# Attention units in pairs, over four row strips and four column strips

## The diff under test

The eight units of an image are taken in pairs. `scores(u)` of the pair's two units now goes through all four strips in turn, each into its own bank (0 to 3), for group 0 and then for group 1; a unit is now group `head(n, h)[0]` over two of the strips. It waits until the exponentials of both units of the pair before are done. The value products of a pair also run over all four column strips, for which the flipped weights of two units are kept (one tile more, in space of `WC` or `WAB`). The jobs of the two units, the flips of the second one, and VectorE's steps are put in another order. The load of the first half of the feed-forward's down weights, whose space that tile uses in layer 3, goes behind the layer's last projection.

```diff
-        PT = SC[:, 2048:3072].rearrange("p (s h j n) -> p s h j n", s=2, h=2, j=2)
+        PT = {l: [half.rearrange("p (s h j n) -> p s h j n", s=2, h=2, j=2) for half in (SC[:, 2048:3072], other)]
+              for l, other in ((2, WC[:, 0:1024]), (3, WAB[:, 2 * HALF - 1024:2 * HALF]))}
...
-            sp.wait_ge(exp_[2]["du"], HEAD + 2 * last)
-            sp.dma_start(f_w2[0], a["fw2"][0:F3 // 2, :].rearrange("(k p) n -> p k n", p=P)).then_inc(ld_f, 16)
...
             sp.wait_ge(att["y"], HEAD + 2 * 2 * B)
             sp.dma_start(f_w1[:, KC - 1, :], up[KC - 1]).then_inc(ld_f, 16)
+            sp.dma_start(f_w2[0], a["fw2"][0:F3 // 2, :].rearrange("(k p) n -> p k n", p=P)).then_inc(ld_f, 16)
...
                 def scores(u):
...
                     if u >= 2:
-                        pe.wait_ge(s["e"], HEAD + u - 1)
+                        pe.wait_ge(s["e"], HEAD + u)
                     w = P * keys(causal_, t)
                     if causal_:
-                        for r in range(2):
-                            nc.tensor.matmul(two_banks(n)[:, 2 * r:2 * r + 2, P * t:P * t + P], identb[:, :],
+                        for q in range(HPG):
+                            nc.tensor.matmul(two_banks(q // 2)[:, q % 2 * 2:q % 2 * 2 + 2, P * t:P * t + P], identb[:, :],
                                              causalb[:, :].unsqueeze(1).to_broadcast([P, 2, P]), start=True, stop=False, skip_group_check=True)
                     for h in range(2):
-                        for r in range(2):
-                            g, q = head(n, 2 * r + h)
+                        for q in range(HPG):
+                            g = head(n, h)[0]
                             rows = slice(HD * q, HD * q + HD)
-                            last = nc.tensor.matmul(two_banks(n)[:, 2 * r + h, 0:w], qT[b % 2][rows, g, P * t:P * t + P],
+                            last = nc.tensor.matmul(two_banks(q // 2)[:, q % 2 * 2 + h, 0:w], qT[b % 2][rows, g, P * t:P * t + P],
                                                     kT[b % 2][rows, g, 0:w], start=not causal_, stop=True, skip_group_check=causal_)
-                    last.then_inc(s["s"], 1)
+                            if h and q % 2:
+                                last.then_inc(s["s"], 1)
...
                     for f in range(2):
-                        pe.wait_ge(s["pt"], HEAD + 2 * u + f + 1)
+                        pe.wait_ge(s["pt"], HEAD + 2 * u + f + 3)
                         for j in range(keys(causal_, t)):
-                            for hh in range(2):
-                                group, q = head(n, 2 * hh + f)
+                            for q in range(HPG):
+                                group = head(n, f)[0]
                                 c = HD * (HPG * group + q)
                                 last = nc.tensor.matmul(PS[HD * q:HD * q + HD, 6, P * group:P * group + P], V[b % 2][:, j, c:c + HD],
-                                                        PT[:, f, hh, j, :], start=j == 0, stop=j == keys(causal_, t) - 1,
+                                                        PT[l][q // 2][:, f, q % 2, j, :], start=j == 0, stop=j == keys(causal_, t) - 1,
                                                         tile_position=(0, HD * q))
-                    if g == NG - 1:
+                    if g == NG - 2:
                         last.then_inc(s["ctx"], 1)
...
-                scores(UNITS * b0 + 1)
-                for u in range(UNITS * b0, end):
+                for u in range(UNITS * b0, end, 2):
                     b, n = u // UNITS, u % UNITS
                     flips(u)
                     if u + 2 < end:
                         scores(u + 2)
                     job(b, n)
+                    flips(u + 1)
+                    job_after(b, n)
+                    job(b, n + 1)
                     mixes(u)
-                    job_after(b, n)
+                    job_after(b, n + 1)
...
                 values_out(b0, 0, 4)
                 tops(UNITS * b0)
-                values_out(b0, 1, 5)
                 tops(UNITS * b0 + 1)
                 weights(UNITS * b0)
-                for u in range(UNITS * b0, end):
+                values_out(b0, 1, 5)
+                for u in range(UNITS * b0, end, 2):
                     b, n = u // UNITS, u % UNITS
-                    if u + 1 < end:
-                        weights(u + 1)
+                    weights(u + 1)
...
                     if u + 2 < end:
                         tops(u + 2)
+                        tops(u + 3)
                     rest(b, n)
+                    if u + 2 < end:
+                        weights(u + 2)
+                    rest(b, n + 1)
```

More of the change, by code:

```diff
@@ L439, in _ @@
                 sp.dma_start(w_3[n], a[w].rearrange("(k p) n -> p k n", p=P)).then_inc(ld_a3, 16)
-            last = table(sp, tiles, 0, NT2, 1)
             load_back(2)
-            sp.wait_ge(exp_[2]["du"], HEAD + 2 * last)
-            sp.dma_start(f_w2[0], a["fw2"][0:F3 // 2, :].rearrange("(k p) n -> p k n", p=P)).then_inc(ld_f, 16)
             up = a["fw1"].rearrange("(k p) n -> k p n", p=P)
@@ L1089, in flipped @@
                         src = PS[:, 4 + f, :].rearrange("p (h j n) -> p h j n", h=2, j=2)
-                        nc.scalar.activation(PT[:, f, :, 0:w, :], src[:, :, 0:w, :], ACT.Copy).then_inc(s["pt"], 1)
+                        nc.scalar.activation(PT[l][u % 2][:, f, :, 0:w, :], src[:, :, 0:w, :], ACT.Copy).then_inc(s["pt"], 1)
                 def context_high(b, t):
```

## What the kernel has to compute

```python
def attention(x, Wq, Wk, Wv, Wo):             # layer 2: biases, no mask; layer 3: causal
    q, k, v = heads(x @ Wq), heads(x @ Wk), heads(x @ Wv)        # 4 images, 256 tokens, 16 heads of 32
    scores = jnp.einsum('bhqd,bhkd->bhqk', q, k)
    scores = jnp.where(causal, scores, -jnp.inf)                 # layer 3 only
    w = jax.nn.softmax(scores / jnp.sqrt(HD), axis=-1)
    ctx = jnp.einsum('bhqk,bhkd->bhqd', w, v)
    return merge(ctx) @ Wo
```

## Baseline

| | |
|---|---|
| time, median of 3 | 1958.44 us (1956.66 to 1958.95) |
| profiled execution: time, span | 1957.29 us, 1955.5 us |
| TensorE matmuls busy | 1769.0 us (90%) |
| TensorE weight loads busy | 1465.5 us (75%) |
| VectorE, ScalarE busy | 993.3 us (51%), 755.2 us (39%) |
| score matmuls (L736) | 512 records, 216.1 to 1183.7 us |
| value matmuls (L766) | 896 records, 229.0 to 1192.3 us |

### Its profile

One profiled execution on the slowest core, in us unless ns is written; L12 is line 12 of the kernel. 1 busy time (PEld: TensorE's weight loads), 2 busy tenths in 40 slices (PEclk: granted clock), 3 DMA queues, 4 the chain that ended last, 5 costly groups with the idle time before them and its releaser, 6 DMA issues.

```text
span 1955.5 us, 32499 instructions
## 1 busy us (share of the span) xinstructions
PE 1769.0 (90%) x9980; PEld 1465.5 (75%) x9981; DVE 993.3 (51%) x1841; ACT 755.2 (39%) x1587; POOL 350.0 (18%) x418
## 2 busy tenths in 40 slices
PE   8998899979989999999589996899899898999982
PEld 3898777758768888888467774688688787898871
DVE  2233555565644435454465556434463635455665
ACT  1230355543233324343345454444343234344451
POOL 0030100000221212232221104000000342344430
PEclk9999899989999999999789996899999999999995
DMA  6000000120033344445600020000400015445566
GB/s 239 0 0 0 1 1 1 66 76 1 1 118 142 150 161 160 161 150 198 226 7 1 1 108 22 1 1 1 189 32 1 0 21 171 161 165 192 198 211 226
DMA packets 75416, 174.14 MB, mean 89 GB/s; under 512 B 16288, under 2 KB 22592, under 8 KB 69696
## 3 DMA queue, kind: packets, MB, share of 16 engines
q1 hardware_dynamic: 64064, 141.45, 20.1%
q0 software_dynamic: 11264, 31.53, 4.7%
HBM read 150.87 MB, written 22.08 MB: 88 GB/s over the span
## 4 chain that ended last, share of the span: by engine, by line
PE 77%; DVE 12%; ACT 4%; DMA 3%; issue 2%; POOL 1%; DVEq 0%; SPq 0%; ACTq 0%; POOLq 0%
PE PS L610 25%; PE PS L948 18%; PE PS L968 9%; PE PS L910 9%; PE PS L614 6%; PE PS L668 6%; PE PS L736 2%; PE PS L766 2%; DVE R L1369 2%; ACT SC L1081 2%; DVE mx L1429 1%; DVE SC L1440 1%; DVE SC L1517 1%; PE PS L622 1%; DVE XL L1524 1%
## 5 line engine op out<-in xcount | busy, mean ns | idle before, releaser
L948 PE MATMUL PS<-WE,XE 128*128 128x512 f32 (+1 forms) x1944 | 398.5, 363 | 8.6 <-DVE WE L1712 7.3
L948 PEld LDWEIGHTS PS<-WE,XE 128*128 128x128 f32 x1944 | 341.0, 190 | 50.2 <-issue 9.0
L610 PE MATMUL PS<-XH,GU 128*128 128x512 f32 x864 | 280.2, 393 | 14.1 <-DVE XL L1524 9.6
L614 PE MATMUL PS<-CST,SC 128*128 128x128 f32 (+2 forms) x1149 | 179.1, 292 | 76.5 <-DVE SC L1404 26.7
L614 PEld LDWEIGHTS PS<-CST,SC 128*128 128x128 f32 (+2 forms) x1149 | 141.2, 149 | 114.5 <-issue 39.3
L968 PE MATMUL PS<-WE,XE 128*128 128x512 f32 (+1 forms) x855 | 215.2, 403 | 11.8 <-DVE WE L1712 6.7
L1712 DVE TENSOR_TENSOR WE<-WC,WE 128x704 fp32r<-128x704 f32 (+2 forms) x144 | 191.4, 1369 | 64.6 <-ACT WE L1203 42.0
L910 PE MATMUL PS<-DN,HID 128*128 128x512 f32 x840 | 202.3, 390 | 3.4 <-DVE HID L1696 3.2
L610 PEld LDWEIGHTS PS<-XH,GU 128*128 128x128 f32 x864 | 163.8, 190 | 50.0 <-DVE XL L1524 9.9
L968 PEld LDWEIGHTS PS<-WE,XE 128*128 128x128 f32 (+1 forms) x855 | 158.6, 191 | 45.5 <-DVE WE L1712 7.5
L910 PEld LDWEIGHTS PS<-DN,HID 128*128 128x128 f32 x840 | 157.3, 188 | 37.5 <-DVE HID L1696 5.0
(11 more groups left out here) (213 smaller groups left out, 2353.2 us busy)
## 6 DMA issues: line engine op xcount, KB each, us to landing
WC<-in_e_gu SPq DMA_DIRECT2D x16, 2048.0 KB, 8.4
WC<-in_e_gu SPq DMA_DIRECT2D x32, 704.0 KB, 4.2
WC<-in_e_d SPq DMA_DIRECT2D x16, 1024.0 KB, 7.2
WC<-in_e_d SPq DMA_DIRECT2D x16, 512.0 KB, 4.0
WAB<-ytok SPq DMA_DIRECT2D x8, 1024.0 KB, 12.3
WAB<-in_s_w SPq DMA_DIRECT2D x1, 5632.0 KB, 15.9
WAB<-in_base_gu SPq DMA_DIRECT2D x4, 1024.0 KB, 6.1
xrows<-SC SPq DMA_DIRECT2D x16, 256.0 KB, 2.5
```

The source lines that it names most:

```text
L610: last = nc.tensor.matmul(out, lhsT, rhs, start=n == 0, stop=n == len(pairs) - 1)
L614: return nc.tensor.transpose(out, src, ident if ident_ is None else ident_)
L948: last = nc.tensor.matmul(PS[:, 2 * blk + part, 0:bw], lhsT, rhs, start=k == 0 and m == 0, stop=k == KC - 1 and m == 2)
```

## On the chip

The edit saved 1.1% of the run time.

The changed kernel takes 1937.18 us (median of 4 runs, 1936.06 to 1937.91), the kernel before 1958.7 us in the same comparison. The ratio is 0.9893, with a 95% interval of 0.9881 to 0.9906: 21.5 us, or 1.1%, faster. The profiled execution has a span of 1936.1 us (1955.5 before).

What follows compares the result with a forecast made beforehand. TensorE was taken to bound the kernel where the change acts. Saving 35 us beside the next image's maps and 4 in the last images, less 12 for new waits, gave -27 us: 1931 us, range 1910 to 1957.

Steps and rivals of the forecast that it cites:

- 35 us saved beside the next image's maps: Three of four images per layer: 36 wide units times 0.85 and 12 narrow ones times 0.4 make 35 us.
- TensorE bounds the stretch, so what it saves is saved: First attention layer: TensorE busy 47.28 of 48 us, so its savings shorten the span unless a new wait replaces them.
- Score records at half the time: Scores at 256 keys: four strips in four banks take 66 ns a record instead of 133, saving 0.5 us a unit.
- Value records: Value products: 62 ns a record, 31 at best over four column strips; 0.35 us a unit estimated saved.
- Narrow units: Units of 128 keys: save about half of what wide ones do, counted as 0.4 us each for 12 units.
- New waits: Job 0, projection and job 1 stand closer in two units: 2 us lost in each of six images, 12 us.
- Last images: Each layer's last image, held by the chain through reduction, exponentials and weights: 4 us saved in all.
- The load of the feed-forward's first down weights: Feed-forward weights loaded later have the whole normalization to land in: cost zero.
- The way to the other side: Loads or issue already set 133 and 62 ns, so only new waits remain: 1968 us; slower given 0.12.

## Review

### Why the prediction was right, and which of its terms were off

The time, 1937.18 us, fell in the range of 1910 to 1957 us and 6 us above the predicted 1931. The direction and the mechanism held. The sum was 35 us saved beside the next image's maps, less 12 for new waits, plus 4 in the last images, which makes 27. Measured on the same stretches it is 44 less 26 plus 3, which makes 21. Two terms were mis-sized, in opposite ways, and that the total came near is in part luck: with 35 saved and 26 lost, only 12 us would have been left.

The main cause of the gain is that scores and value products of two units run over four strips at once. In the changed kernel 16 score records take 1.07 us where 8 took 1.06, and 32 value records 1.01 us where 16 took 1.00. When the strips were held apart by a wait, with everything else of the change kept, the kernel took 1983.2 us, 46 more; an estimated 12 of these are the wait's own. With the value products alone held apart it took 1964.1 us.

- "TensorE bounds the stretch, so what it saves is saved": right at the start and less so with every microsecond saved. It was busy 188 of 200 us in layer 2's attention and is busy 159 of 182 now; in layer 3's it was busy 180 of 199 and is busy 157 of 196.
- Score records at half the time: predicted 66 ns instead of 133, measured 67. Right.
- Value records: 0.35 us a unit was predicted, for fear that loads or issue set the pace; measured 0.49 (62 to 32 ns). Narrow units, those with 128 keys, were given 0.4 us and saved 0.6. By the measured paces the three images that run beside maps save 36 x 1.02 + 12 x 0.6 = 44 us in the two layers, where 35 were predicted; with the last images it is 59.
- New waits: 12 us were charged, 2 for each of six images, for job 0, projection and job 1, which now stand close together. This is the step that failed. The first three images of each layer, up to the first flips of the last, took 159.2 and 160.0 us before and 143.2 and 157.8 after, so 18 of the 44 us came through and 26 were lost. TensorE's waits in these stretches grew from 17.3 to 40.9 us, which is 23.5 of the 26. The wait that was foreseen came as foreseen in two images of layer 2 (1.98 + 0.83 us an image, 0.7 before); in layer 3 it was mostly there before (2.42 us, and 2.55 + 0.83 now). Not foreseen were the waits for the exponentials of the pair's second unit, which ScalarE does behind the next image's columns (6.8 us in layer 3, none before), and for the queries, which VectorE gives out behind the next statistics (5.5 us, 1.8 before). The first flips of layer 3, behind two reductions now, wait 5.3 us instead of 4.0.
- The slower clock was not in the sum. Over both attentions 59 us were saved by pace, the waits grew by 31 (30.9 to 61.6) and 21 were seen, which leaves 7. TensorE's busy time fell by 52 us and not by 59, so the 7 us are matmuls that took longer. By the granted clock of the two attentions, twice the share below 1 times their lengths, TensorE spent an estimated 36 us at the lower of its two levels before and 61 after. No run changed the clock alone.
- Last images: 4 us were charged as a gain, for stretches that the chain through reduction, exponentials and weights holds. Measured are 2.2 and 0.8 us, together 3, of the 15 that the paces save there. Right in size and in reason: the loop of the pair is closed by the other engines, as the timeline of the changed kernel shows:

```profile
369.43 1.09 PE L613 MATMUL PS<-CST,SC 128*128 128x128 f32 x8
370.87 1.22 DVE L1433 TENSOR_REDUCE mx<-PS 128x4 f32<-128x1024 f32 x1
371.00 0.47 ACT L1085 ACTIVATE SC<-PS,nm 128x256 f32<-128x256 f32 x1 [1.89 <-DVE nm L1434]
372.81 1.09 ACT L1094 ACTIVATE WC<-PS 128x512 f32<-128x512 f32 x2
373.47 0.30 PE L768 MATMUL PS<-SC,WAB 128*32 128x128 f32 x2 [2.95 <-ACT WC L1094]
...
375.21 1.97 PE L613 MATMUL PS<-CST,SC 128*128 128x128 f32 x8 [0.41 <-DVE SC L1444]
```

  The flips of the second unit are done at 370.5, their copy waits on ScalarE behind exponentials that themselves wait for a maximum, TensorE stands for 2.95 us, and the eight flips behind it take 1.97 us instead of 1.09. With one set of four banks for a pair, the next scores cannot start under the old ones' exponentials.
- The load of the feed-forward's first down weights, moved behind the last projection, was charged at zero. It is issued at 1177.8 us and lands in 10.4 us; ScalarE first copies from it at 1209.6 and waits for nothing there. Right.
- The way to the other side was that four strips run no further side by side than two. It was priced at 1968 us; by its own terms, 1958 and 12 for the new waits, it is 1970. It did not happen. With the strips held apart the kernel took 1983 us, an estimated 1971 without the wait's own cost, so the price was about right.

That the given-back time lies in the order of the hand-overs was tested in part. Moving the columns' low part and the queries ahead on VectorE alone gave 1933.9 us, no clear gain: one wait of layer 3 went from 5.5 to 1.6 us and the next one from 0.9 to 5.6. Moving ScalarE's exponentials ahead of the second columns as well gave 1922.6 us. Half of what this gained in the attentions is shorter waits (7.7 us) and half is matmuls that ran faster (8.1 us of TensorE's busy time, at a higher granted clock). The waits are still 53.9 us there, 23 more than in the kernel before; no run took these away.

### What to carry to other kernels

Small matmuls on different strips pay when those of several units stand together between two pieces of full-array work; look at the start of the group behind them, not at their own durations, to see whether a second unit comes for free. Before merging two units, list what other engines hand over between them and how long each takes, both in the engine's order and in the buffers: TensorE's own saving (59 us) was easy to size, and 31 us of it went to waits that were each below 3.2 us but one. A wait of TensorE can cost more than itself: behind one of 1.98 us two matmuls took 1.06 us instead of 0.63, at the lower clock.

### What the runs showed of the hardware

Strips do not start in program order. With all products of strips 0 and 1 placed ahead of those of strips 2 and 3 in the program, four score records still started within 50 ns, and the sixteen took 1.08 us; only a wait between the halves brought 2.26 us. The trace does not name the strips; that all four worked from the start follows from the paces. An experiment that is to serialize strips must therefore use a wait between them, not the order of the instructions.

A strip's round of 256 columns starts about 0.21 us after the one before (0.32 from the first to the second) whether two or four strips run, and 128-column value records of four column strips come every 32 ns. No floor of loads or issue was met down to these 32 ns.
